# Moving the cached values of a paged attention from page loads to indirect gathers

## The chip, the cores and the metric

The kernel runs on one core of one Trainium2 chip. The metric is device time in microseconds (us) of one execution, the median of the runs of each kernel. The kernel is written by hand for the chip's engines: TensorE (PE in the rows; PEld are its weight loads), VectorE (DVE), ScalarE (ACT), GpSimd (POOL) and SyncE (SP), which only issues transfers and waits. A "q" behind a name (SPq) stands for that engine's instruction queue.

## The reference

The input is 32 sequences of 32 tokens with 512 features. Layer 0 multiplies every sequence by one of 16 matrices and runs a mixture of 16 experts (4 per token) with a shared expert. Layer 1, the part that matters here, is attention over a paged cache, and behind it a linear layer with routed low-rank adapters. The attention, in short:

```python
q = rope(rmsnorm(x @ Wq.T), pos)          # 32 sequences, 32 tokens, 32 heads of 128
k = rope(rmsnorm(x @ Wk.T), pos)          # 8 key heads of 128
v = x @ Wv.T
kc = k_cache[block_table].reshape(32, 512, 8, 128)   # 16 pages of 32 tokens per sequence
vc = v_cache[block_table].reshape(32, 512, 8, 128)
scores = q @ concat([kc, k]).T * scale    # 544 keys; cached ones behind the length are masked
o = softmax(scores) @ concat([vc, v])
return o @ Wo.T
```

The block table is data: which 16 of the 64 pages a sequence uses is known only when the kernel runs. One sequence uses 2 MB of cached keys and 2 MB of cached values in float32.

## The kernel before

The stages follow one another: conditioning and gate, shared expert and routed experts (to about 366 us), gathering of the experts' rows and the value projection, the query and key projections with their rotation (447 to 721 us), attention (721 to 1520 us), the output projection, and the last linear layer.

**Rotation.** Ten blocks of 512 columns (eight of queries, two of keys) are projected for 8 groups of 128 tokens each. ScalarE copies every transposed tile into `stage`, and SyncE stores it to `rope_dram` (L416), 80 stores in all. A tile holds 4 sequences (`BG`), so a store writes 4 x 128 rows of 512 bytes. `rope_dram` lies by block, sequence and feature.

**Attention.** A step is one key head of one sequence with its four query heads; 8 steps are a sequence, 32 steps a group of four sequences (`G` = 8 groups, 256 steps). In step i TensorE transposes the probabilities of step i (L1049, L1050), makes the scores of step i+2 (L1040, L1041), and multiplies the values of step i (L1058, and L1060 for the new tokens). VectorE adds the mask and finds the maximum (L1488), scales by the sum (L1494, L1496) and copies half of the transposed probabilities and the result out of PSUM (L1505, L1509); ScalarE takes the exponential (L751) and copies the other half. Keys and values lie in two slots each (`k_sb`, `v_sb`), one per sequence in turn. TensorE waits for a sequence's keys two steps before its first step and for its values in its first step. The loops over groups are hardware loops: one group an iteration on TensorE and SyncE, two groups on VectorE and ScalarE.

**SyncE's queue.** From sequence 2 on one function loads a sequence; it stands in order of the queue, and each line of it is told in the rows by its number:

```python
def load_sequence(b, j, after):
    pages = page_numbers(b)               # L386: one load of 16 page numbers, 16 register steps
    sp.wait_ge(scores_done, after)        # the scores of the sequence two before are done
    load_new(b, j % 2)                    # L401, L402: rotated queries and new keys
    load_keys(j % 2, pages, 0, NPP)       # L377: 16 pages
    sp.wait_ge(pv_done, after)            # its values were used
    load_new_values(b, j % 2)             # L395
    load_values(j % 2, pages, 0, NPP)     # L372: 16 pages
```

Sequences 0 and 1 are loaded during the rotation (`load_pages`). Each page is 128 KB. A value page goes to 32 partitions in rows of 4 KB, a key page to 128 partitions in rows of 1 KB. At the end of each group ScalarE stores 2 MB of head outputs (`store_heads`).

**GpSimd** rotates half of each head (L556, L558) until 717 us and has nothing to do in the attention. Earlier it gathers rows by indirect transfers: 128 rows of 2 KB for each expert tile (L524), and the experts' results (L544). The small inputs at the start are loaded from its queue too (L502 to L513).

Of the kernel before, what the change touches and what calls it, by code (L numbers as in the profile page):

```python
# [30 lines left out]
I32 = mybir.dt.int32  # L31
# [5 lines left out]
P = 128  # L37
# [46 lines left out]
def build(nc, x, condition, page_table, seqlens, cond_w, gate_wt, gate_bias, experts, k_pages, v_pages, wqkv, wo,  # L84
# [3 lines left out]
    with ctx:  # L88
# [6 lines left out]
        def dram(name, shape):  # L95
            return nc.dram_tensor(name, shape, F32, kind="Internal").ap()
# [3 lines left out]
        x1_dram = dram("x1_dram", (T, H))  # L100
        rope_dram = dram("rope_dram", (NQ_BLK + NK_BLK, NB, D, REP * S))
        vnew_dram = dram("vnew_dram", (T, HK * D))
# [24 lines left out]
        tile_use = sb("tile_use", [1, 2 * TCOL], I32)  # L127
        tiles_end = sb("tiles_end", [1, E], I32)
        small = sb("small", [P, 512])

# [67 lines left out]
        q_sb = [q_all[:, i * NQ_BLK * P:(i + 1) * NQ_BLK * P].rearrange("p (n t) -> p n t", n=NQ_BLK) for i in range(2)]  # L198
        v1_blk = q_all[:, :].rearrange("p (k n) -> p k n", k=KC)
        stage = sb("stage", [P, 2, 512])  # L200
        mask_all = sb("mask_all", [P, 2 * LK])
# [5 lines left out]
        p_sb = [p_all[:, i * LK:(i + 1) * LK] for i in range(RING)]  # L207
        pt_sb = [stage[:, s, :] for s in range(2)]
        ptn_sb = [sb(f"ptn_sb{s}", [P, P]) for s in range(2)]
        negmax = sb("negmax", [P, RING])  # L210
# [67 lines left out]
        dve_step, pool_step, pos_step, pad_zero = sem("dve_step"), sem("pool_step"), sem("pos_step"), sem("pad_zero")  # L278
        scores_seen = sem("scores_seen")

        N_LORA, N_CONST, N_NORM = 6, 7, 5
# [32 lines left out]
        def _(sp):  # L314
# [82 lines left out]
            def load_new(b, slot):  # L397

                rope = (rope_dram[:, b].rearrange("n d t -> d n t") if isinstance(b, int) else
                        rope_dram[:, bass.ds(b, 1)].rearrange("n o d t -> (o d) n t"))  # L400
                sp.dma_start(q_sb[slot][:, :, :], rope[:, 0:NQ_BLK, :]).then_inc(kq_in[slot], DMA)  # L401
                sp.dma_start(k_sb[slot][:, NPP, :].rearrange("p (n t) -> p n t", n=NK_BLK), rope[:, NQ_BLK:ROPE_BLK, :])\  # L402
                    .then_inc(kq_in[slot], DMA)

            def store_rope(n, load=False, prefetch=None, new=False):
# [6 lines left out]
                for g in range(G):  # L412
                    sp.wait_ge(rstage_ready, n * G + (g + 1))
                    dst = (rope_dram[n, g * BG:(g + 1) * BG] if isinstance(n, int) else
                           rope_dram[bass.ds(n, 1), g * BG:(g + 1) * BG].rearrange("o b d t -> (o b) d t"))
                    sp.dma_start(dst.rearrange("b d t -> d b t"),  # L416
                                 stage[:, g % 2, :].rearrange("p (b t) -> p b t", b=BG)).then_inc(rstored[g % 2], DMA)
                    if load and g == KC:
                        load_block(n + (NV_BLK + 2), n * KC + (NV_BLK + 2) * KC)
                    if prefetch is not None:  # L420
                        load_pages(slot, pages, first + (last - first) * g // G, first + (last - first) * (g + 1) // G,
                                   NPP - PPC if slot == 1 else NPP)
                    if new and g == 2:

                        sp.wait_ge(rstored[0], (n * (G // 2) + 1) * DMA)
                        for slot_new in range(2):
                            sp.wait_ge(vstored[slot_new], NV_BLK * G // 2 * DMA)
                        for slot_new in range(2):
                            load_new(slot_new, slot_new)
                            load_new_values(slot_new, slot_new)  # L430
# [14 lines left out]
            def load_sequence(b, j, after):  # L445
# [5 lines left out]
                load_new_values(b, j % 2)  # L451
                load_values(j % 2, pages, 0, NPP)

# [37 lines left out]
        def _(pool):  # L491
# [10 lines left out]
            pool.dma_start(seq_i[:, :], seqlens.to_broadcast([P, NB])).then_inc(norm_in, DMA)  # L502
            pool.dma_start(tokpos[:, :], token_pos).then_inc(norm_in, DMA)
            pool.dma_start(small[:, 128:128 + 2 * D], norms.to_broadcast([P, 2 * D])).then_inc(norm_in, DMA)
            pool.dma_start(freq, inv_freq.to_broadcast([P, HALF])).then_inc(norm_in, DMA)
# [61 lines left out]
            for n in range(NQ_BLK, ROPE_BLK):  # L567
                for g in range(G):
                    rot_second(n * G + g, g, 1)


            pool.wait_ge(lora_in, N_LORA * DMA)
# [271 lines left out]
        def _(pe):  # L844
# [217 lines left out]

            KQ_DMA, V_DMA = (NPP + 2) * DMA, (NPP + 1) * DMA

            def attention_group(g, first=False, final=False):
                for n in range(STEPS):
# [9 lines left out]
                    if hk == 0:  # L1076
                        pe.wait_ge(v_in[j % 2], g * (2 * V_DMA) + (j // 2 + 1) * V_DMA)
                    values(i, n, j % 2, hk, first and n == 0)
# [93 lines left out]
        def _(dve):  # L1172
# [31 lines left out]
            for j in range(BG):  # L1204
                rows = slice(S * j, S * j + S)
                nc.vector.tensor_copy(pos[rows, :], seq_i[rows, :].rearrange("p (g j) -> p g j", j=BG)[:, :, j]).then_inc(pos_step, 1)
            dve.wait_ge(pos_step, BG)
            chain(nc.vector.tensor_scalar(pos, pos, tokpos[:, 0:1], None, ALU.add))
            chain(nc.vector.tensor_tensor(ang, pos.unsqueeze(2).to_broadcast([P, G, HALF]),
                                          freq.unsqueeze(1).to_broadcast([P, G, HALF]), ALU.mult))  # L1210
# [458 lines left out]
```

## Time and profile before

| | |
|---|---|
| median of 3 runs | 1749.16 us (1749.06 to 1752.57) |
| the profiled execution, its own time | 1748.66 us |
| its span in the profile | 1746.9 us |
| TensorE busy | 1568.8 us (90%) |
| VectorE busy | 1138.2 us (65%) |
| ScalarE busy | 754.2 us (43%) |
| GpSimd busy | 296.6 us (17%) |
| attention stage | 721 to 1520 us |

The span leaves out 1.8 us of the execution's own time. Busy shares are averages over stages with different limits, and TensorE's instructions overlap, so a share of 90% does not say that TensorE is at its limit everywhere. The profile's chain of waits goes back from the last instruction, at each step to what released it. "DMA share" is the busy share of the core's 16 transfer engines. "issue" is time in which an engine waited for nothing that the profile shows.

### The profile page before, as it was taken

Reading aid. Unit: us, or ns where it says so; the run is one execution under the profiler, and the core shown is the slowest. Engines: PE = TensorE matmul, PEld = TensorE weight load, DVE = VectorE, ACT = ScalarE, POOL = GpSimd, SP = SyncE. Lnnn points to the kernel's source line nnn. Section 1 sums busy time; section 2 is a strip of 40 time slices with the busy share of each in tenths; the row PEclk is TensorE's granted clock in tenths of the full one; section 3 lists DMA queues with packets and bytes.
Section 4 is the critical chain, followed back from the end, with each engine's and each line's share of the span. In section 5 each row is a group of like instructions: output and inputs, shape, how many; then the busy total and the mean of one; then the engine's idle time right before and its main releaser. Section 6 shows DMA issues by size and latency. Waiting matters only on the chain.

```text
span 1746.9 us, 32988 instructions
## 1 busy us (share of the span) xinstructions
PE 1568.8 (90%) x8710; PEld 1267.3 (73%) x8711; DVE 1138.2 (65%) x2479; ACT 754.2 (43%) x2298; POOL 296.6 (17%) x320
## 2 busy tenths in 40 slices
PE   4999999959999999899798888888898988999999
PEld 3466666648777777688687777777787877778886
DVE  2767767764788888677576666756666666643344
ACT  2135656523556565444343344434444444423331
POOL 3012222243566666300000000000000000020000
PEclk9999999989999999899999999999999999999999
DMA  5333674356433565377687787767777778554421
GB/s 193 131 109 126 224 257 170 102 159 208 131 122 101 161 176 164 102 216 225 182 229 218 215 237 208 241 184 218 236 215 218 227 238 234 144 166 132 132 83 49
DMA packets 247309, 309.29 MB, mean 177 GB/s; under 512 B 25571, under 2 KB 202243, under 8 KB 242452
## 3 DMA queue, kind: packets, MB, share of 16 engines
q1 hardware_dynamic: 229092, 255.94, 49.3%
q10 hardware_dynamic: 10928, 30.54, 4.6%
q0 software_dynamic: 7168, 21.60, 4.3%
q14 instruction: 94, 0.77, 0.2%
q8 instruction: 27, 0.44, 0.1%
HBM read 249.53 MB, written 58.46 MB: 176 GB/s over the span
## 4 chain that ended last, share of the span: by engine, by line
PE 48%; SPq 29%; issue 13%; DVE 5%; ACT 3%; DMA 2%; POOL 1%; DVEq 0%; ACTq 0%; POOLq 0%
SPq L377 11%; SPq L372 10%; SPq L386 5%; PE ps L887 5%; PE ps L985 4%; PE ps L987 4%; PE ps L986 4%; PE ps L1092 3%; PE ps L1093 3%; PE ps L1094 3%; PE ps L911 2%; PE ps L1058 2%; PE ps L913 2%; PE ps L912 2%; PE ps L1009 2%
## 5 line engine op out<-in xcount | busy, mean ns | idle before, releaser
L751 ACT ACTIVATE p_all<-p_all,negmax 128x544 f32<-128x544 f32 x256 | 191.6, 748 | 408.0 <-DVE negmax L1488 407.8
L1058 PEld LDWEIGHTS ps<-stage,cache 128*128 128x128 f32 x2048 | 260.6, 197 | 88.1 <-DMA cache<-in_v_pages 34.2
L1058 PE MATMUL ps<-stage,cache 128*128 128x128 f32 x2048 | 284.7, 284 | 41.3 <-DMA cache<-in_v_pages 24.1
L1488 DVE CUSTOM_DVE_ANT_0 p_all<-ps,mask_all 128x544 f32<-128x544 f32 x256 | 185.4, 724 | 86.0 <-PE ps L1041 67.2
L1040 PE MATMUL ps<-cache,q_all 128*128 128x288 f32 x512 | 176.4, 427 | 51.7 <-DMA cache<-in_k_pages 51.0
L985 PE MATMUL ps<-w_hi,x_hi 128*128 128x512 f32 x384 | 158.7, 413 | 6.1 <-DVE x_lo L1415 5.1
L1041 PE MATMUL ps<-cache,q_all 128*128 128x256 f32 x512 | 158.6, 393 | 0.0
L1049 PE MATMUL ps<-ident,p_all 128*128 128x128 f32 x1024 | 156.3, 276 | 2.3 <-DVE p_all L1496 2.3
L1505 DVE COPY stage<-ps 128x256 f32<-128x256 f32 x256 | 108.5, 424 | 69.9 <-PE ps L1050 63.5
L1341 DVE TENSOR_TENSOR w_lo<-cache,w_hi 128x1024 fp32r<-128x1024 f32 x94 | 114.6, 1220 | 58.5 <-ACT w_hi L612 56.7
L987 PE MATMUL ps<-w_hi,x_lo 128*128 128x512 f32 x384 | 151.0, 393 | 0.0
L986 PE MATMUL ps<-w_lo,x_hi 128*128 128x512 f32 x384 | 150.0, 391 | 0.0
L573 POOL TENSOR_TENSOR cache<-cache 128x4096 f32<-128x4096 f32 x1 | 9.0, 9011 | 817.3 <-DMA cache<-x_dram 817.3
L1496 DVE TENSOR_SCALAR p_all<-p_all,rowsum 128x544 f32<-128x544 f32 x256 | 128.8, 503 | 9.1
L702 ACT ACTIVATE mask_all<-ps 128x128 f32<-128x128 f32 x320 | 84.3, 278 | 115.9 <-PE ps L987 115.8
L1049 PEld LDWEIGHTS ps<-ident,p_all 128*128 128x128 f32 x1024 | 123.0, 144 | 2.8 <-DVE p_all L1496 2.8
L1040 PEld LDWEIGHTS ps<-cache,q_all 128*128 128x128 f32 x512 | 80.6, 198 | 59.9 <-DMA cache<-in_k_pages 55.5
L1041 PEld LDWEIGHTS ps<-cache,q_all 128*128 128x128 f32 x512 | 101.6, 198 | 29.3
L760 ACT ACTIVATE stage<-ps 128x256 f32<-128x256 f32 x256 | 94.3, 368 | 53.0 <-PE ps L1050 46.8
L612 ACT ACTIVATE w_hi<-cache 128x1024 fp32r x94 | 94.3, 1051 | 42.2 <-issue 36.1
L556 POOL TENSOR_TENSOR p_all<-cache,ot_sb 128x256 f32<-128x256 f32 x80 | 88.0, 1101 | 127.2 <-DVE cache L1440 127.2
L1092 PE MATMUL ps<-wo_hi,o_hi 128*128 128x512 f32 x256 | 100.9, 394 | 3.8 <-DVE o_lo L1515 3.8
(226 smaller groups left out, 3056.6 us busy)
## 6 DMA issues: line engine op xcount, KB each, us to landing
cache<-in_k_pages SPq DMA_DIRECT2D x512, 128.0 KB, 2.9
cache<-in_v_pages SPq DMA_DIRECT2D x512, 128.0 KB, 3.5
cache<-in_experts SPq DMA_DIRECT2D x16, 1536.0 KB, 7.3
rope_dram<-stage SPq DMA_DIRECT2D x80, 256.0 KB, 2.5
q_all<-rope_dram SPq DMA_DIRECT2D x32, 512.0 KB, 4.1
arena<-o_dram SPq DMA_DIRECT2D x30, 448.0 KB, 3.9
routed_dram<-arena ACTq DMA_DIRECT2D x47, 256.0 KB, 2.0
wstage<-in_wqkv SPq DMA_DIRECT2D x11, 1024.0 KB, 5.4
```

Of the source, the lines that this page charges most:

```text
L372: sp.dma_start(v_sb[slot][q * PSIZE:(q + 1) * PSIZE, c, :], v_pages[bass.ds(pages[n], 1)].rearrange("o t n -> (o t) n")).then_inc(v_in[slo ...
L377: sp.dma_start(k_sb[slot][:, n, :], k_pages[bass.ds(pages[n], 1)].rearrange("o d n -> (o d) n"))\
L751: nc.scalar.activation(p_sb[n % RING][:, :], p_sb[n % RING][:, :], ACT.Exp, bias=negmax[:, n % RING:n % RING + 1], scale=-1.0, accum_out=r ...
L985: mm(bank(s), x_hi[:, k, group], w_hi[slot][:, k, :], start=k == 0, stop=False)
L986: mm(bank(s), x_hi[:, k, group], w_lo[slot][:, k, :], start=False, stop=False)
L987: last = mm(bank(s), x_lo[:, k, group], w_hi[slot][:, k, :], start=False, stop=k == KC - 1)
L1040: mm(st[:, FIRST:512], q_sb[slot][:, hk, :], keys[:, 0:NPP // 2 + 1], start=True, stop=True)
L1041: last = mm(st[:, 512:FIRST + LK], q_sb[slot][:, hk, :], keys[:, NPP // 2 + 1:], start=True, stop=True)
L1049: transpose(dst, p[:, c * P:(c + 1) * P], ident[:, :])
L1058: mm(bank(6)[:, 0:P], v_sb[slot][:, c, hk * D:(hk + 1) * D], pt_sb[n % 2][:, c * P:(c + 1) * P], start=c == 0, stop=False)
L1092: mm(bank(g), o_hi[s][:, group], wo_hi[s][:, :], start=first, stop=False)
L1488: nc.vector.tensor_tensor_reduce(out=p_sb[n % RING][:, :], in0=ps[n % 2][:, FIRST:FIRST + LK], in1=mask[slot][:, :], scale=1.0, scalar=3.0 ...
```

## The change

GpSimd gets a list of row numbers for every sequence, which VectorE works out once at the start from the page table (page number times 32 plus the token's place in the page). During the attention GpSimd gathers the 512 value rows of a sequence in four indirect transfers of 128 rows of 4 KB. SyncE's 16 value loads per sequence go, from sequence 2 on; sequences 0 and 1 are still loaded by page. `rope_dram` now lies by sequence, feature and block, so that a sequence's queries are one run of 4 KB per partition where they were eight runs of 512 bytes.

```diff
-        rope_dram = dram("rope_dram", (NQ_BLK + NK_BLK, NB, D, REP * S))
+        rope_dram = dram("rope_dram", (NB, D, NQ_BLK + NK_BLK, REP * S))
...
+        value_rows = sb("value_rows", [P, NB * LC], U32)
+        rows_now = sb("rows_now", [P, 2 * LC], U32)
...
+        pages_all = nc.alloc_sbuf_tensor_at("pages_all", [P, NB * NPP], I32, offset=stage_at)
+        pages_f = stage[:, 1, 0:NB * LC]
...
             def load_new(b, slot):
-                rope = (rope_dram[:, b].rearrange("n d t -> d n t") if isinstance(b, int) else
-                        rope_dram[:, bass.ds(b, 1)].rearrange("n o d t -> (o d) n t"))
+                rope = rope_dram[b] if isinstance(b, int) else rope_dram[bass.ds(b, 1)].rearrange("o d n t -> (o d) n t")
...
-                    dst = (rope_dram[n, g * BG:(g + 1) * BG] if isinstance(n, int) else
-                           rope_dram[bass.ds(n, 1), g * BG:(g + 1) * BG].rearrange("o b d t -> (o b) d t"))
-                    sp.dma_start(dst.rearrange("b d t -> d b t"),
+                    dst = (rope_dram[g * BG:(g + 1) * BG, :, n, :].rearrange("b d t -> d b t") if isinstance(n, int) else
+                           rope_dram[g * BG:(g + 1) * BG, :, bass.ds(n, 1), :].rearrange("b d o t -> d b (o t)"))
+                    sp.dma_start(dst,
...
                 load_new_values(b, j % 2)
-                load_values(j % 2, pages, 0, NPP)
...
             pool.dma_start(tokpos[:, :], token_pos).then_inc(norm_in, DMA)
+            pool.dma_start(pages_all[:, :], page_table.to_broadcast([P, NB * NPP])).then_inc(pages_in, DMA)
...
+            def gather_values(b, slot, uses, used):
+                at = value_rows[:, b * LC:(b + 1) * LC] if isinstance(b, int) else value_rows[:, bass.ds(b * LC, LC)]
+                pool.wait_ge(pv_done, used)
+                pool.sem_inc(gather_turn, 1)
+                nc.gpsimd.tensor_copy(rows_now[:, slot * LC:(slot + 1) * LC], at).then_inc(rows_now_ready, 1)
+                pool.wait_ge(rows_now_ready, uses)
+                pool.sem_inc(gather_turn, 1)
+                for c in range(LC):
+                    nc.gpsimd.indirect_dma_start(
+                        out=v_sb[slot][:, c, :], out_offset=None, in_=v_rows,
+                        in_offset=bass.IndirectOffsetOnAxis(ap=rows_now[:, slot * LC + c:slot * LC + c + 1], axis=0))\
+                        .then_inc(gathered_in[slot], DMA)
+            v_rows = v_pages.rearrange("g t n -> (g t) n")
+            pool.wait_ge(value_rows_ready, 1)
+            with pool.Fori(0, G - 1) as g:
+                for j in range(BG):
+                    gather_values(g * BG + (j + 2), j % 2, g * BG + (j + 1), g * STEPS + (j + 1) * HK)
+            for j in range(BG - 2):
+                gather_values((G - 1) * BG + j + 2, j, (G - 1) * BG + j + 1, (G - 1) * STEPS + (j + 1) * HK)
...
                     if hk == 0:
-                        pe.wait_ge(v_in[j % 2], g * (2 * V_DMA) + (j // 2 + 1) * V_DMA)
+                        pe.wait_ge(v_in[j % 2], g * (2 * DMA) + (j // 2 * DMA + V_FIRST))
+                        if not first or j >= 2:
+                            pe.wait_ge(gathered_in[j % 2], (g * 2 + j // 2) * (LC * DMA))
...
             chain(nc.vector.tensor_scalar(pos, pos, tokpos[:, 0:1], None, ALU.add))
+            dve.wait_ge(pages_in, DMA)
+            by_chunk = pages_all[:, :].rearrange("p (n q) -> p n q", q=PPC)
+            for q in range(PPC):
+                rows = slice(q * PSIZE, (q + 1) * PSIZE)
+                nc.vector.tensor_copy(pages_f[rows, :], by_chunk[rows, :, q]).then_inc(rows_made, 1)
+            dve.wait_ge(rows_made, PPC)
+            chain(nc.vector.tensor_scalar(pages_f, pages_f, float(PSIZE), tokpos[:, 0:1], ALU.mult, ALU.add))
+            nc.vector.tensor_copy(value_rows[:, :], pages_f).then_inc(value_rows_ready, 1)
```

## Rows read from the trace of the kernel before

**Rows 1.** The page's chain that ended last, by line, shares of the span.
```profile
SPq L377 11%; SPq L372 10%; SPq L386 5%; PE ps L887 5%; PE ps L985 4%; PE ps L987 4%; PE ps L986 4%; PE ps L1092 3%; PE ps L1093 3%; PE ps L1094 3%; PE ps L911 2%; PE ps L1058 2%; PE ps L913 2%; PE ps L912 2%; PE ps L1009 2%
```

**Rows 2.** Timeline of SP's queue in one group: start us, us, instructions, count.
```profile
952.57 8.08 SPq L377 DMA_DIRECT2D cache<-in_k_pages  x16
...
961.30 7.60 SPq L372 DMA_DIRECT2D cache<-in_v_pages  x16
...
1021.57 12.74 SPq L377 DMA_DIRECT2D cache<-in_k_pages  x16
```

**Rows 3.** Chain of waits in order of time, same group: start us, us, what.
```profile
946.04 0.98 SPq L386
...
951.36 0.41 SPq L401
...
1042.44 4.43 issue
```

**Rows 4.** Windows: two early sequences and one later group of four.
```profile
core 0: us, PE busy (x) PEld busy (x) DVE busy (x) ACT busy (x) POOL busy (x), PEclk, DMA share, GB/s
749.00:770.35 21.35, 21.03 (x152) 18.63 (x153) 16.48 (x50) 10.32 (x32) 0.00 (x0) 1.00 0.69 193
...
791.71:813.06 21.35, 21.03 (x153) 18.64 (x153) 16.48 (x50) 10.31 (x32) 0.00 (x0) 1.00 0.83 235
...
1017.30:1118.80 101.50, 88.20 (x609) 77.82 (x608) 66.68 (x199) 41.71 (x130) 0.00 (x0) 0.97 0.77 218
```

**Rows 5.** Timeline of PE in that stage, instructions with idle time before them.
```profile
995.90 1.16 PE L1058 MATMUL ps<-stage,cache 128*128 128x128 f32 x8 [1.63 <-DMA cache<-in_v_pages]
...
1014.67 1.13 PE L1058 MATMUL ps<-stage,cache 128*128 128x128 f32 x8 [0.41 <-issue]
...
1020.14 1.13 PE L1058 MATMUL ps<-stage,cache 128*128 128x128 f32 x8 [2.65 <-DVE stage L1505]
...
1037.38 0.75 PE L1040 MATMUL ps<-cache,q_all 128*128 128x288 f32 x2 [2.42 <-DMA cache<-in_k_pages]
```

**Rows 6.** Timeline of PE, last group: steps 230 and 255.
```profile
1447.07 1.64 PE L1058 MATMUL ps<-stage,cache 128*128 128x128 f32 x8
...
1519.48 1.13 PE L1058 MATMUL ps<-stage,cache 128*128 128x128 f32 x8 [0.67 <-ACT ptn_sb L761]
```

**Rows 7.** Line L377, key pages: from issue to landing.
```profile
DMA to landing us min/median/max: 2.0/2.9/8.5
```

**Rows 8.** Windows while SP issues keys, values, and keys beside a store.
```profile
953.00:960.60 7.60, 7.46 (x56) 6.50 (x54) 5.92 (x19) 3.62 (x13) 0.00 (x0) 1.00 1.01 306
...
984.50:991.00 6.50, 6.50 (x47) 5.51 (x44) 4.97 (x16) 3.21 (x11) 0.00 (x0) 1.00 1.02 246
...
1021.00:1031.00 10.00, 10.00 (x76) 8.99 (x74) 7.71 (x25) 5.07 (x16) 0.00 (x0) 1.00 0.96 341
```

**Rows 9.** Lines L524 and L544, GpSimd's gathers of 128 rows: ns, then landing.
```profile
L524 POOL DMA_INDIRECT arena<-y_dram,tile_tok x47: 961/970/1767, 98.0 to 347.2; - x47
...
DMA to landing us min/median/max: 3.2/3.9/8.1
...
L544 POOL DMA_INDIRECT cache<-routed_dram,slot_u x32: 942/1024/1408, 368.7 to 410.2; - x32
...
DMA to landing us min/median/max: 3.5/4.6/6.4
```

**Rows 10.** Timeline of one step of attention: VectorE's scaling, TensorE's use.
```profile
735.41 0.50 DVE L1496 TENSOR_SCALAR p_all<-p_all,rowsum 128x544 f32<-128x544 f32 x1
...
736.60 0.47 PEld L1049 LDWEIGHTS ps<-ident,p_all 128*128 128x128 f32 x4
```

**Rows 11.** Line L1381 (VectorE, ns): beside GpSimd's rotation, then beside gathers.
```profile
L1381 DVE TENSOR_TENSOR w_lo<-wstage,w_hi x44: 676/791/1208, 359.2 to 683.2; 128x512 fp32r<-128x512 f32 x44
L1381 DVE TENSOR_TENSOR w_lo<-q_all,w_hi x4: 682/684/685, 369.0 to 370.8; 128x512 fp32r<-128x512 f32 x4
```

**Rows 12.** Timeline at the start: a load from GpSimd, VectorE's first gate work.
```profile
14.98 0.54 POOL L504 DMA_DIRECT2D small<-in_norms  x1
...
48.83 0.29 DVE L1246 TENSOR_TENSOR small<-small,gbias 128x128 f32<-128x128 f32 x1 [18.03 <-ACT small L588]
```

More of the change, by code:

```diff
@@ L199, in build @@
         v1_blk = q_all[:, :].rearrange("p (k n) -> p k n", k=KC)
+        stage_at = nc.sbuf_base
         stage = sb("stage", [P, 2, 512])
@@ L279, in build @@
         scores_seen = sem("scores_seen")
+        pages_in, rows_made, value_rows_ready, rows_now_ready = map(sem, ("pages_in", "rows_made", "value_rows_ready", "rows_now_ready"))
+        gathered_in = [sem(f"gathered_in{s}") for s in range(2)]
         N_LORA, N_CONST, N_NORM = 6, 7, 5
@@ L1061, in values @@
                     .then_inc(pv_done, 1)
-            KQ_DMA, V_DMA = (NPP + 2) * DMA, (NPP + 1) * DMA
+            KQ_DMA, V_FIRST = (NPP + 2) * DMA, (NPP + 1) * DMA
             def attention_group(g, first=False, final=False):
```

## The prediction

> **What bounds the kernel now.** I read the page's chain of waits by line first: its three longest entries are not on a compute engine but on SyncE's queue, the key pages, the value pages and the page numbers, 26% of the span together [rows 1]. All three belong to the attention, so the question is how the attention's 799 us are made up. The timeline of SP's queue answers it. In one sequence SyncE issues 16 key pages in 8.08 us and 16 value pages in 7.60 us [rows 2], and in front of them it spends 951.36 - 946.04 = 5.3 us on page numbers [rows 3]. From the first page number (946.04) to the last value page (961.30 + 7.60) it takes 22.9 us, and the queue has no wait in it. At the end of a group the loop's way back costs 4.43 us [rows 3], and once a group the keys take 12.74 us instead of 8.08 [rows 2]. Four sequences make 4 x 22.9 + 4.4 + 4.7 = 100.7 us, and a group takes 101.5 [rows 4]. SyncE's issuing is the pace of the attention.
>
> What would be the pace without it? The first group still runs on pages loaded ahead. I cut windows at the start of the value product of step 7 and of every eighth step behind it: two of these sequences take 21.35 us each, with TensorE busy 21.03 and its clock at 1.00 [rows 4]. Here TensorE is the limit, at 2.67 us a step. Later it idles in front of the first key and the first value product of a sequence, and the releaser is a page transfer (2.42 and 1.63 us) [rows 5]. So 101.5 us is paid for 4 x 21.35 = 85.4 us of TensorE's work.
>
> **The change part by part.**
>
> *Value loads leave SyncE.* A sequence costs SyncE 961.30 - 946.04 = 15.3 us instead of 22.9, and 19.7 us where the loop turns. Both lie under TensorE's 21.35. The sequence with slow keys may need 4.7 us more, 24.4 if it is also the turning one, and is then 3.0 us late. The keys have room for it: from their release to their use there is a sequence of TensorE's time, and issue plus the longest landing is 8.08 + 8.5 = 16.6 us [rows 2, 7], which leaves 4.7.
>
> *Gathers on GpSimd.* The trace has gathers of 128 rows, but of 2 KB: 0.97 and 1.02 us on GpSimd by the median, 1.77 at the longest, landing in 3.9 and 4.6 us, at the longest 8.1 [rows 9]. For rows of 4 KB I take 1.02 to 1.77 us each, so 4.1 to 7.1 us for four, and up to 8.1 us of landing: 15.2 us at worst. GpSimd starts when the values of the sequence two before were used, and the new ones are wanted one sequence later, 21.35 us. The cover is TensorE's work on the sequence between; it is gone when a gather takes over (21.35 - 8.1) / 4 = 3.3 us. What queues behind the waits on GpSimd is only the next sequence's gathers and, after the attention, one addition. Price in the sum: nothing.
>
> *The transfers themselves.* A group moves 218 GB/s x 101.5 us = 22.1 MB, 5.5 MB a sequence, with the transfer engines 77% busy [rows 4], that is 19.5 us busy per sequence. That is under 21.35, but not by much. Value pages run at 246 GB/s with the engines full, keys with queries and new keys at 306, and keys beside the store of head outputs at 341 [rows 8]. At 246 for everything a sequence needs 22.5 us, 1.1 over TensorE; at 306 it needs 18.1. A gather writes all 128 partitions where a value page wrote 32, and the queries come in runs of 4 KB instead of 512 bytes, so I take the upper end: covered. The early sequence that needed 235 GB/s was served without a wait of TensorE [rows 4].
>
> The Trainium skill's page "DMA: Bandwidth & Descriptors", section "Issuing engines are not separate DMA queues", says that transfers started by several engines share the same 16 transfer engines and that a second issuer saves only issue time. By it the gain ends where those engines are full, which is the second rival below; the issue time that it calls usually small is 7.60 us of 22.9 here.
>
> *Rotated heads by sequence.* The 80 stores keep their size and their runs of 512 bytes; only the pitch in DRAM changes, and a tile's buffer is used again two tiles later, so I cost it at nothing. Landing later by more than those two tiles would stop ScalarE in the rotation. The loads of queries lose small pieces; they lie under TensorE too.
>
> *The start.* One more load on GpSimd's queue, 0.54 us as its neighbours [rows 12], delays the loads behind it. On VectorE four copies, a multiply-add and a cast of 128 columns are added, some 1.7 us by six times the 0.29 us of its neighbour on 128 columns [rows 12]; VectorE idles 18.03 us before its first gate work [rows 12], which hides them. The added 256 KB at 246 GB/s [rows 8] are 1 us of transfer beside the small weights that TensorE waits for at the start: 0 to 1, I take 0.5.
>
> *The sum.* From 749.00, the value product of step 7, to that of step 255 there are 31 sequences: 31 x 21.35 = 661.9, so 1410.9. Turning VectorE's and ScalarE's loops shows as 1020.14 - 1014.67 = 5.5 us for one step of 2.67 [rows 5], 2.8 more; they turn twice, 5.6. TensorE's own loop turns in between; I take the 0.41 of the bare issue gap [rows 5] for five turns, 2. The last group has work of the output projection in it: steps 230 to 255 took 1519.48 - 1447.07 = 72.4 us [rows 6] where 25 x 2.67 = 66.7 are clean, and some of the 5.7 is the clock recovering behind a key wait, so I take 5. Step 255 then starts at 1410.9 + 5.6 + 2 + 5 = 1423.5 instead of 1519.48: 96.0 us less. With 0.5 for the start, and 2 us for single late keys where the head outputs are stored (0 to 8), the execution's own 1748.66 us becomes 1748.7 - 96.0 + 0.5 + 2 = 1655.2 us. That execution is 0.5 us under the runs' median of 1749.16, so I forecast 1655. From the other side, six looped groups lose 101.5 - 85.4 = 16.1 us each, 97.
>
> **The rivals.**
>
> *VectorE and the gathers hold each other up.* L1496 reads and writes SBUF at 544 columns in 0.50 us, and ends at 735.91, 0.69 us before TensorE needs it [rows 10]. If a gather kept it waiting, the wait would go through the maximum and the exponential into the next step, and TensorE never catches up. 120 gathers of 1.02 us in steps of 2.67 meet a start of L1496 in 38% of cases, 46 times. Between nothing (the 0.69 us take it up) and the whole 1.02 us, that is 0 to 47 us, in the middle 23: 1678. Against it: VectorE's subtraction on 512 columns took 682 to 685 ns beside gathers, but up to 1208 beside GpSimd's rotation [rows 11]. That op reads two tiles, though, and L1496 one. The Trainium skill's page "SBUF — State Buffer", section "SBUF: two separate sides", says that a VectorE op that uses both of its port pairs and a GpSimd op exclude each other for a whole instruction. By that rule this rival comes true, at up to 1702; no gather in this trace ran beside such an op.
>
> *The transfer engines become the bound.* They are full whenever SyncE issues [rows 8]. If everything ran at 246 GB/s, 22.5 us a sequence would be the pace: 30 x 1.1 = 34 us more, 1689. Middle 1672. For it: 77% busy now becomes over 90% in the shorter time. Against it: 341 GB/s where three streams ran together [rows 8].
>
> *The gathers become the bound, and the kernel slower.* If each gather had to land before the next is made, four at the longest landing of 8.1 us would take 32.4 us a sequence against 101.5 / 4 = 25.4 now: 30 x 7.0 = 210 us more, about 1959. It decides from 25.4 / 4 = 6.3 us a gather. Against it: a median of 1.02 us on GpSimd with a landing of 4.6, so the next is issued long before the last has landed [rows 9].
>
> *Nothing moves.* If SyncE were fast only as the transfer engines let it, taking loads from it would give nothing: 1749. That needs a ceiling of 218 GB/s; 306 and 341 were reached [rows 8].
>
> **How the numbers follow.** TensorE's pace with little left over, 1655 (1647 to 1664): 0.64. VectorE held up, 1678 (1661 to 1702): 0.17. Transfers, 1672 (1655 to 1689): 0.13. Gathers as the bound: 0.03. Nothing moves: 0.02. Something still better: 0.01. The low end, 1647, leaves out the start, the late keys and the extra of the last group. The high end, 1687, holds about two thirds of the second case and nearly all of the third; with the first that is some 0.87, and I go no wider. Less than 0.2% (3.5 us) could not be told from no change. Faster 0.95, within 0.2% 0.02, slower 0.03.
>
> **What would show it.** Right: SyncE's lines gone from the chain, which runs through TensorE; SyncE waiting for scores in nearly every sequence; sequences of 21.4 us in the middle groups; gathers of 1.0 to 1.8 us; transfer engines 80 to 90% busy. Wrong: L1496 longer than 0.50 us or starting late beside gathers; TensorE waiting for the gathered values or for keys in every sequence; gathers of over 3.3 us; a rotation stage longer than before.

## The result, and the profile after

The changed kernel takes 1663.15 us (median of 4 runs, 1658.78 to 1665.23) against 1750.87 for the kernel before (4 runs, 1749.06 to 1752.87). The ratio is 0.9493, with a 95% interval from 0.9474 to 0.9513. The forecast was 1655.0, in a range of 1647 to 1687: the sign and the place are as forecast, the time is 8 us over. The profiled execution took 1658.78 us, with a span of 1656.7.

The chain that ended last, by engine and by line, answers to [rows 1]:

```profile
PE 84%; issue 5%; DVE 4%; ACT 3%; DMA 2%; SPq 1%; POOL 1%; ACTq 0%; DVEq 0%; POOLq 0%
PE ps L1086 15%; PE ps L1068 7%; PE ps L1077 7%; PE ps L1069 7%; PE ps L915 5%; PE ps L1013 4%; PE ps L1015 4%; PE ps L1014 4%; PE ps L1122 4%; PE ps L1123 4%; PE ps L1124 4%; PE ps L1088 3%; PE ps L939 2%; PE ps L941 2%; PE ps L940 2%
```

SyncE's queue has fallen from 26% in three lines to 1%, and the attention's products on TensorE stand in its place. The value product that was L1058 is L1086 now. SyncE's timeline shows why (start, us, instruction; it answers to [rows 2, 3]):

```profile
870.18 0.34 SPq L407 DMA_DIRECT2D q_all<-rope_dram  x1
...
871.23 8.53 SPq L384 DMA_DIRECT2D cache<-in_k_pages  x16
879.96 0.33 SPq L402 DMA_DIRECT2D wstage<-vnew_dram  x1
891.64 0.35 SPq L407 DMA_DIRECT2D q_all<-rope_dram  x1
```

From 870.18 to 880.29 SyncE issues a sequence's loads. The 11.35 us behind that hold the page numbers, which took 5.3 before [rows 3], and a wait. What SyncE's queue waited for between 770 and 1340 us (us in total, times, longest):

```profile
SPq L407 <- PE ps L1069: 161.4, 26, 11.8
```

It waited 26 times for TensorE's scores, 6.2 us in the mean. In the same stage of the kernel before (770 to 1440 us) its queue shows no wait at all.

TensorE's products over steps 8 to 255, grouped by line, with the idle time in front of them and its releasers at the end of the row:

```profile
L1086 PE MATMUL ps<-stage,cache 128*128 128x128 f32 x1923 | 261.5, 279 | 25.8 <-issue 15.5 <-DVE stage L1543 8.5 <-ACT ptn_sb L789 1.7
L1068 PE MATMUL ps<-cache,q_all 128*128 128x288 f32 x476 | 155.7, 409 | 0.0
```

No page transfer and no gather is among the releasers. Before, keys and values were what ended TensorE's idle time [rows 5]. What is left is 15.5 us of bare issue gaps, 0.41 in nearly every sequence, and 8.5 us behind VectorE's copy L1543.

Windows of the attention, from one value product to another (columns as in [rows 4]): an early sequence, one beside the store of head outputs, a clean one, a clean group of four, the sequence in which VectorE's and ScalarE's loops turn, and the last group.

```profile
747.01:768.37 21.36, 21.03 (x153) 18.65 (x153) 16.49 (x50) 10.31 (x32) 4.34 (x5) 1.00 0.72 233
811.07:832.66 21.59, 21.18 (x152) 18.65 (x153) 16.38 (x50) 10.35 (x32) 3.95 (x5) 1.00 0.94 324
854.12:875.57 21.45, 21.04 (x152) 18.63 (x153) 16.40 (x50) 10.30 (x32) 4.40 (x5) 1.00 0.75 234
897.03:982.94 85.91, 84.26 (x608) 74.56 (x609) 65.60 (x197) 41.23 (x128) 17.15 (x20) 1.00 0.78 258
982.94:1011.07 28.13, 23.98 (x153) 21.21 (x153) 16.31 (x50) 10.42 (x32) 3.95 (x5) 0.88 0.76 253
1336.20:1429.67 93.47, 85.07 (x600) 74.82 (x601) 67.39 (x196) 43.31 (x130) 12.69 (x15) 0.98 0.61 200
```

A clean group takes 85.91 where the later group of [rows 4] took 101.50. Two places are expensive: the turn of the loops, 28.13 us for one sequence, and the last group, 93.47. TensorE's timeline at these two places and at the end (answers to [rows 5, 6]):

```profile
982.94 1.13 PE L1086 MATMUL ps<-stage,cache 128*128 128x128 f32 x8 [0.41 <-issue]
...
989.49 2.05 PE L1086 MATMUL ps<-stage,cache 128*128 128x128 f32 x8 [3.73 <-DVE stage L1543]
...
1356.91 1.82 PE L1086 MATMUL ps<-stage,cache 128*128 128x128 f32 x8 [2.25 <-issue]
...
1429.67 1.13 PE L1086 MATMUL ps<-stage,cache 128*128 128x128 f32 x8 [0.67 <-ACT ptn_sb L789]
```

The first product behind each of the two gaps takes 2.05 and 1.82 us instead of 1.05 to 1.13: it runs at a lower granted clock, 0.50 and 0.53 in the 3.6 us from the start of each. Step 255 starts at 1429.67 instead of 1519.48. From step 7 to step 255 the attention takes 682.66 us where it took 770.48, which is 87.8 less; the medians of the runs differ by 87.7. All of the gain is here. The forecast had 674.5 for this stretch and 2 more for late keys, so 6.2 of the 8 us that it missed are here. The other 2 are not assigned: the profiled execution lies 4.4 us under the median, and executions differ by as much ahead of the attention (g_again, below).

The gathers and VectorE's scaling, both in ns (minimum, median, maximum), with the gathers' time from issue to landing between them; they answer to [rows 9, 10]:

```profile
L587 POOL DMA_INDIRECT cache<-in_v_pages,rows_now x120: 933/940/1189, 749.7 to 1389.2; - x120
...
DMA to landing us min/median/max: 5.0/7.0/15.1
...
L1534 DVE TENSOR_SCALAR p_all<-p_all,rowsum x256: 502/503/696, 724.7 to 1427.0; 128x544 f32<-128x544 f32 x128
```

### The profile page after: what moved, and what is told of

It is laid out like the page before. It is cut to its first block, busy times and chain, and to the rows that moved or that the text cites. A ratio compares the mean times of both kernels' runs of the same rounds, so it can differ in the third digit from the quotient of the medians.

```text
span 1656.7 us, 32336 instructions
## 1 busy us (share of the span) xinstructions
PE 1544.6 (93%) x8710; PEld 1248.1 (75%) x8711; DVE 1137.0 (69%) x2485; ACT 754.0 (46%) x2298; POOL 425.0 (26%) x471
## 4 chain that ended last, share of the span: by engine, by line
PE 84%; issue 5%; DVE 4%; ACT 3%; DMA 2%; SPq 1%; POOL 1%; ACTq 0%; DVEq 0%; POOLq 0%
PE ps L1086 15%; PE ps L1068 7%; PE ps L1077 7%; PE ps L1069 7%; PE ps L915 5%; PE ps L1013 4%; PE ps L1015 4%; PE ps L1014 4%; PE ps L1122 4%; PE ps L1123 4%; PE ps L1124 4%; PE ps L1088 3%; PE ps L939 2%; PE ps L941 2%; PE ps L940 2%
## 5 line engine op out<-in xcount | busy, mean ns | idle before, releaser
L1086 PEld LDWEIGHTS ps<-stage,cache 128*128 128x128 f32 x2048 | 251.2, 193 | 74.5 <-DVE stage L1543 27.6
L1086 PE MATMUL ps<-stage,cache 128*128 128x128 f32 x2048 | 278.7, 279 | 26.1 <-issue 15.9
L1068 PE MATMUL ps<-cache,q_all 128*128 128x288 f32 x512 | 169.2, 412 | 0.7 <-ACT stage L745 0.7
L1069 PE MATMUL ps<-cache,q_all 128*128 128x256 f32 x512 | 153.8, 382 | 0.0
L1543 DVE COPY stage<-ps 128x256 f32<-128x256 f32 x256 | 108.3, 423 | 66.1 <-PE ps L1078 58.1
L587 POOL DMA_INDIRECT cache<-in_v_pages,rows_now x120 | 122.8, 1023 | 54.0 <-issue 29.2
L1534 DVE TENSOR_SCALAR p_all<-p_all,rowsum 128x544 f32<-128x544 f32 x256 | 129.2, 505 | 9.1
L583 POOL COPY rows_now<-value_rows 128x4 uint32 (+1 forms) x30 | 5.6, 185 | 491.3 <-PE ps L1088 491.3
L1069 PEld LDWEIGHTS ps<-cache,q_all 128*128 128x128 f32 x512 | 98.4, 192 | 27.6
L788 ACT ACTIVATE stage<-ps 128x256 f32<-128x256 f32 x256 | 94.2, 368 | 25.6 <-PE ps L1078 16.6
```

Source lines behind the costliest of these rows:

```text
L587: nc.gpsimd.indirect_dma_start(out=v_sb[slot][:, c, :], out_offset=None, in_=v_rows, in_offset=bass.IndirectOffsetOnAxis(ap=rows_now[:, sl ...
L1068: mm(st[:, FIRST:512], q_sb[slot][:, hk, :], keys[:, 0:NPP // 2 + 1], start=True, stop=True)
L1069: last = mm(st[:, 512:FIRST + LK], q_sb[slot][:, hk, :], keys[:, NPP // 2 + 1:], start=True, stop=True)
L1086: mm(bank(6)[:, 0:P], v_sb[slot][:, c, hk * D:(hk + 1) * D], pt_sb[n % 2][:, c * P:(c + 1) * P], start=c == 0, stop=False)
L1534: nc.vector.tensor_scalar(p_sb[n % RING][:, :], p_sb[n % RING][:, :], rowsum[:, n % RING:n % RING + 1], None, ALU.mult).then_inc(p_ready, 1)
```

## The experiments

Each ratio is to the kernel before, run beside it on the same chip. "Attention" is the time from the value product of step 7 to that of step 255 in the profile of each kernel.

| kernel | median us | ratio (95%) | attention us |
|---|---|---|---|
| before | 1750.87 | | 770.48 |
| changed | 1663.15 | 0.9493 (0.9474 to 0.9513) | 682.66 |
| g_again | 1662.33 | 0.9499 (0.9474 to 0.9524) | 682.45 |
| g_old_rope | 1660.01 | 0.9484 (0.9468 to 0.9499) | 682.67 |
| p_new_rope | 1746.99 | 0.9984 (0.9971 to 0.9996) | 769.07 |
| p_half_numbers | 1683.39 | 0.9615 (0.9599 to 0.9631) | 703.80 |
| g_one | 1656.30 | 0.9466 (0.9446 to 0.9487) | 680.23 |
| g_seven | 1665.82 | 0.9522 (0.9489 to 0.9556) | 686.34 |
| g_unroll | 1650.75 | 0.9435 (0.9408 to 0.9463) | 668.79 |
| g_unroll_v | 1657.44 | 0.9463 (0.9435 to 0.9491) | 678.54 |
| g_unroll_s | 1665.63 | 0.9504 (0.9473 to 0.9535) | 685.70 |
| g_mask | 1652.57 | 0.9449 (0.9424 to 0.9474) | 675.70 |
| g_heads | 1660.16 | 0.9485 (0.9459 to 0.9510) | 679.57 |
| g_all | 1636.31 | 0.9342 (0.9319 to 0.9365) | 657.19 |

### Was SyncE's issuing the pace? (p_half_numbers)

```diff
-                at = ptab[0:1, b * NPP:(b + 1) * NPP] ...
-                return nc.values_load_multi_w_load_instructions(at, engines=[mybir.EngineType.SP], ...)[1]
+                at = ptab[0:1, b * NPP:b * NPP + NPP // 2] ...
+                return 2 * list(nc.values_load_multi_w_load_instructions(at, engines=[mybir.EngineType.SP], ...)[1])
```

> The kernel before, in which SyncE loads only 8 page numbers of a sequence and uses each twice: half the pages are the wrong ones, the number and the bytes of the transfers are the same. If SyncE's issuing is the pace, the 8 register steps saved (about 0.25 us each, 2.0 us a sequence) come straight off: 30 sequences x 2.0 = 60 us, 1690 us (1680 to 1700). If the transfer engines are the pace, and SyncE only as fast as they let it, the time stays at 1749 (1745 to 1752). If SyncE's page numbers are hidden by anything else it stays too.

It took 1683.39 us, 67 less, with the same number of transfers and bytes. SyncE's timeline in one sequence:

```profile
951.61 0.40 SPq L401 DMA_DIRECT2D q_all<-rope_dram  x1
...
961.23 7.63 SPq L372 DMA_DIRECT2D cache<-in_v_pages  x16
971.83 0.40 SPq L401 DMA_DIRECT2D q_all<-rope_dram  x1
```

Between the last value page (961.23 + 7.63) and the next sequence lie 2.97 us, and 5.3 were spent there before [rows 3]. A sequence takes 20.2 us of the queue instead of 22.9, the 2.7 less come off the end, and TensorE now idles for a page only now and then. SyncE's issuing was the pace; "nothing moves" and transfer engines as the limit of the kernel before are both excluded.

### Does the new layout do any of it? (g_old_rope, p_new_rope)

Both exchange the lines of the change on `rope_dram`, the first back in the changed kernel, the second alone into the kernel before:

```diff
-        rope_dram = dram("rope_dram", (NB, D, NQ_BLK + NK_BLK, REP * S))
+        rope_dram = dram("rope_dram", (NQ_BLK + NK_BLK, NB, D, REP * S))
```

> The changed kernel with one part undone: the rotated heads lie in DRAM by block again, so that a sequence's queries come in eight runs of 512 bytes per partition instead of one of 4 KB. If TensorE sets the pace of the attention and the gathers did it all, the time is that of the changed kernel, 1659 to 1667 us: the packets that come back are under TensorE's work. If the layout carries part of the gain, because small pieces hold up the transfer engines, it is slower: the attention moves about 8 times 128 small pieces more for each sequence, and I would expect at least 10 us more (1673 or over), with TensorE waiting for keys in the trace.

> The kernel before with only the new layout of the rotated heads. If SyncE's issuing is what an attention sequence costs (22.9 us in its queue, no wait), the layout takes no instruction from it: 1747 to 1752 us. If the small pieces slowed the transfers and these slowed SyncE's issuing, key and value issue get shorter than 8.08 and 7.60 us and the time falls, by up to 0.5 us a sequence or 15 us (1735).

With the old layout the changed kernel's attention takes 682.67 us, the same to 0.01. In the kernel before, where SyncE is the pace, the new layout gives 0.16% (0.04 to 0.29%), some 3 us, of which the attention's profile shows 1.4; the rest is not assigned. The layout is worth nothing in the changed kernel.

### What do the gathers cost? (g_one, g_seven)

```diff
-                for c in range(LC):
+                for c in range(1):          # g_one
...
+                for c in range(3 if more else 0):      # g_seven, behind the four
+                    nc.gpsimd.indirect_dma_start(
+                        out=arena[:, 10240 + (slot * 3 + c) * 1024:10240 + (slot * 3 + c + 1) * 1024], ...
```

> The changed kernel with one gather of 128 rows instead of four for each sequence from the third on: three quarters of those sequences' cached values are left out (old contents of the buffer are used), 1.5 MB less of some 5 MB moved per sequence. If TensorE is the pace, as the profile of the changed kernel says, the time stays at 1658 to 1667 us. If the transfer engines still hold something up, or GpSimd's gathers cost VectorE its turn at SBUF (my first rival: 46 meetings of up to 1.02 us), it gets faster: by the 8 us that the prediction missed, to about 1652 to 1656, or by more.

> The changed kernel with seven gathers for each sequence from the third to the one before the last two, instead of four: the three more bring the same rows once more into a part of the buffer that nothing reads. A sequence then moves some 6.6 to 7.1 MB, 310 to 330 GB/s at 21.46 us. If the ceiling of the transfer engines is above that (341 GB/s were seen beside a store), the time is that of the changed kernel, 1658 to 1667. If they saturate below it, as the price of 246 GB/s for everything in my rival has it, a sequence takes up to 7.0 MB / 0.246 = 28 us and the kernel 1663 + 26 x 7 = 1845 us; at 306 GB/s 23 us and about 1700. VectorE's turn at SBUF is tested with it: L1534 stays at 0.50 us if gathers do not hold it up.

g_one's median, 1656.30, is below the 1658 to 1667 that was expected with TensorE as the pace, and its attention does not say why: with a quarter of the gathers the attention is 2.4 us shorter, of the 6.9 by which the medians differ; the rest is not assigned. With seven gathers in place of four the attention is 3.7 us longer. Sequences in the middle are not touched by either: 21.46 us with one gather, with four and, but for a few, with seven. Four groups of g_seven together, and its scaling on VectorE:

```profile
811.00:918.50 107.50, 104.68 (x758) 92.62 (x757) 81.37 (x242) 50.77 (x159) 35.98 (x40) 1.00 0.95 329
...
L1539 DVE TENSOR_SCALAR p_all<-p_all,rowsum x256: 502/503/558, 725.2 to 1431.1; 128x544 f32<-128x544 f32 x128
```

The window holds five sequences at 329 GB/s, with the transfer engines 95% busy and TensorE not held up; in the changed kernel the same five need 271. So the 246 GB/s of value pages [rows 8] was not a ceiling, and the gathers are nowhere near being the bound.

The few us that g_one does gain come out of the last group, 89.86 us instead of 93.47. ScalarE's timeline there, first of the changed kernel, then of g_one (L795 stores 2 MB of head outputs, L800 loads them for the projection once they have landed):

```profile
1342.74 0.35 ACTq L795 DMA_DIRECT2D o_dram<-acc  x1
...
1355.11 0.42 ACTq L800 DMA_DIRECT2D arena<-o_dram  x1
...
1356.28 0.38 ACT L788 ACTIVATE stage<-ps 128x256 f32<-128x256 f32 x1 [2.36 <-issue]
```

```profile
1344.20 0.35 ACTq L795 DMA_DIRECT2D o_dram<-acc  x1
...
1354.59 0.45 ACTq L800 DMA_DIRECT2D arena<-o_dram  x1
...
1355.76 0.38 ACT L788 ACTIVATE stage<-ps 128x256 f32<-128x256 f32 x1 [0.39 <-issue]
```

In the changed kernel that store lands 12.3 us after its issue, at about 1355.0, and ScalarE stands waiting for it in front of the copy L788 that TensorE needs. In g_one it lands in 7.3, and before, its landing took 8.6 to 9.0. The window in which it runs has the transfer engines full:

```profile
1343.00:1355.00 12.00, 11.66 (x84) 10.12 (x82) 9.45 (x29) 5.62 (x18) 0.94 (x1) 1.00 0.99 365
```

So the second rival, the transfer engines, is real in one place of the kernel, and there it costs 3.6 us in this execution. It is not a fixed price: in g_again the store also lands in 12.3 us, and the sequence behind it takes 23.32 us instead of 25.01, 2.0 over 21.35.

### Where most of the missing time is: the turn of the loops (g_unroll, g_unroll_v, g_unroll_s)

```diff
-            with dve.Fori(0, (G - 2) // 2) as h:
+            for h in range((G - 2) // 2):          # VectorE: g_unroll, g_unroll_v
...
-            with act.Fori(0, (G - 2) // 2) as h:
+            for h in range((G - 2) // 2):          # ScalarE: g_unroll, g_unroll_s
```

> The changed kernel with VectorE's and ScalarE's loops over groups of the attention written out. Theory: the two turns of these loops cost TensorE 6.7 and 3.1 us in the profile of the changed kernel (idle, and then matmuls at the lower clock), so 6 to 10 us less: 1652 to 1656. Rival: the instructions of six groups written out have to be fetched, and what the turn cost comes back as such waits: no change or slower.

> The changed kernel with VectorE's attention loop alone written out, ScalarE's left as a loop. In the turns of the changed kernel VectorE sat idle 4.33 and 3.41 us without a wait that the profile shows, ScalarE 2.84 and 3.08. If VectorE is the later one, as the chain has it (TensorE waits for L1543), most of the gain of both written out (13.8 us of the attention) stays away only by what ScalarE's 3 us still cost: 3 to 8 us less than the changed kernel. If the two cost equally and lie beside each other, nothing is won: 1662.

> The changed kernel with ScalarE's attention loop alone written out, VectorE's left as a loop. If VectorE's turn is the later one, it still sets the pace and the time stays within 3 us of the changed kernel's 1662. If ScalarE's turn sets it, it falls by 6 to 12 us.

With both loops written out the attention is 13.7 to 13.9 us shorter, and the median 11.6 under that of g_again beside it. Nothing was paid for the longer code. Up to the last group a sequence now takes 21.35 us, as in the first group (one takes 21.56), though TensorE's own loop still turns once a group: the 0.11 us by which the looped sequences were longer came from VectorE's loop (g_unroll_v has 21.35 too, g_unroll_s 21.46). TensorE at the same turn when VectorE's loop alone, and when ScalarE's alone is written out:

```profile
990.93 2.05 PE L1086 MATMUL ps<-stage,cache 128*128 128x128 f32 x8 [3.49 <-ACT ptn_sb L789]
```

```profile
995.47 2.05 PE L1086 MATMUL ps<-stage,cache 128*128 128x128 f32 x8 [3.43 <-DVE stage L1543]
```

The gap is nearly the same, only the name behind it changes. The two engines turn side by side, and taking one turn away leaves the other: alone, ScalarE's gives nothing, and VectorE's 4 us, most of it those 0.11 us.

The Trainium skill's page "Runtime: NRT & Kernel Launch", section "Instruction fetch mechanics", says that a taken branch whose target is not among the instructions on hand stalls the engine until they are fetched, and that this is one reason why kernels prefer full unrolling. The runs fit it: at that turn VectorE sat 4.33 us and ScalarE 2.84 without a wait that the profile shows, and both gaps are gone when the loops are written out. That it is the fetch itself no run here shows.

### What the same places still hold (g_heads, g_mask, g_all)

```diff
-                if n in (5, 7):
-                    first_heads((n - 5) // 2)        # ScalarE
...
+                if j == 0:                           # SyncE, between its last two sequences
+                    for s in range(2):
+                        sp.wait_ge(o_stored[s], 4 * DMA)
+                    for h in range(2):
+                        sp.dma_start(o_raw[h]..., o_dram[0:G - 1, :, h, :]...).then_inc(head_in[h], DMA)
+                        sp.dma_start(wo_raw[h], wo[:, h, :]).then_inc(head_in[h], DMA)
```

> The changed kernel with the four first transfers of the output projection issued by SyncE between its last two sequences instead of by ScalarE in steps 5 and 7 of the last group. Theory: ScalarE's issuing (2.36 us in the first of the two steps) holds up the copy of the probabilities and with it TensorE (2.25 us idle, then a lower clock), so 3 to 5 us less: 1656 to 1660. Rival: the last keys on SyncE's queue get late by the four issues, or the stall is only moved: no change.

The last group takes 89.44 us instead of 93.47, and the attention 2.9 to 3.1 less. The store still lands in 12.4 us, but it is SyncE that waits for it now, and the sequence behind it takes 21.38 us instead of 25.01: ScalarE's wait was the cost. The medians show 2.2 with overlapping intervals: the profile tells what the runs alone don't.

```diff
-                        if hka == 0:
-                            make_mask(g * BG + ja, ja % 2)
+                        if hka == 0:
+                            dve.wait_ge(mask_ready, g * BG + (ja + 1))
+                        if hka == 4 and not (final and ja == BG - 1):
+                            make_mask(g * BG + (ja + 1), (ja + 1) % 2)
```

> The changed kernel with the mask of a sequence made half a sequence earlier on VectorE, without a wait right behind it. Theory: what makes a sequence of TensorE 21.35 us and not 8 x 2.58 = 20.64 is VectorE's late copy of the probabilities one step behind the mask (0.42 us idle, and what follows), so some 0.7 us of each of 31 sequences comes back: about 20 us less, 1640 us. Rival: the 0.42 us are TensorE's own waits for transfers at the start of a sequence, or the mask only moves its cost to another step: no change, 1658 to 1665.

It took 9.8 us off g_again's median, half of what was expected: sequences of 21.07 instead of 21.46. The bare issue gap in front of one step a sequence was indeed the mask's. But the mask's 0.50 us has to go somewhere on VectorE, and the step after it is now 2.77 us instead of 2.58, with others of 2.65 and 2.67.

> The changed kernel with three edits together: mask earlier, VectorE's and ScalarE's attention loops written out, first head transfers on SyncE. By themselves the three took 9.8, 11.6 and 2.2 us off the median of the changed kernel run beside them. In the attention of the profiles (value product of step 7 to that of step 255) they took 6.9, 13.8 and 3.0 off 682.6. If they add up and nothing new becomes late: 682.6 - 13.8 - 3.0 - 31 x 0.3 for the mask in sequences without a loop turn = 656, so 1662 - 26 = 1636 us (1630 to 1642). Rival: at 20.8 us a sequence the transfer engines, or SyncE with 15.3 us and keys that land late, set the pace: 1643 or over, with TensorE waiting for keys or gathered values.

It took 1636.31 us, and the attention 657.2, against 1636 and 656 expected. Its value product over 556 us of the middle groups, with the idle time in front of it in the last column, and a window of the same stretch:

```profile
L1091 PE MATMUL ps<-stage,cache 128*128 128x128 f32 x1697 | 228.2, 277 | 0.4
...
771.61:1328.00 556.39, 555.96 (x4018) 493.12 (x4018) 436.35 (x1295) 272.55 (x844) 118.80 (x135) 1.00 0.79 260
```

TensorE is busy in 555.96 of 556.39 us: here it really sets the pace alone. This kernel beats both, at 0.9342 of the time before.

### How far one profile goes (g_again)

> The changed kernel once more, as it is, as the base for the three kernels beside it on the same chip: 1658 to 1665 us. With the layout undone it took 1657.87 to 1662.81, so its first runs of 1658.78 to 1665.23 should be repeated. Its spread may come from the clock after TensorE's stalls at the turn of VectorE's and ScalarE's loops; then two profiles differ in that stretch.

The attention repeats to 0.2 us (682.66 and 682.45), and yet the two spans are 1656.7 and 1665.8. The difference lies ahead of it: step 7's value product starts at 747.01 and at 756.16. In the eleven profiles of kernels that make the row numbers at the start it lies between these two, 750.2 in the mean; the three of kernels with the old front part have 749.00 to 749.92. One place of several is an early product, in the changed kernel and in g_again (ns, minimum, median, maximum):

```profile
L893 PE MATMUL ps<-arena,cache x64: 179/263/375, 38.4 to 47.5; 128*128 128x16 f32 x64
```

```profile
L893 PE MATMUL ps<-arena,cache x64: 180/374/376, 40.0 to 50.9; 128*128 128x16 f32 x64
```

The expectation that the spread comes from the loop turns was wrong in the main: they differ by 6.67 + 3.12 against 5.21 + 5.96 us only.

## Why the prediction was right, and where it was wrong

- **SyncE as the pace of the kernel before, and TensorE behind it at 21.35 us a sequence**: right. p_half_numbers shows the first. For the second, g_unroll has 21.35 in every group up to the last, but for one sequence. Not all of the 21.35 is TensorE's: 0.3 were VectorE's mask (g_mask, 21.07).
- **The turn of the loops, 5.6 + 2 us**: mis-sized. The six looped groups take 525.1 us where 6 x 85.4 = 512.4 are clean: 12.7 instead of 7.6 (14.2 in g_again). The 2.8 us of a turn were read from a single turn, a gap of 2.65 us [rows 5] behind which the granted clock stayed at 1.00. In the changed kernel the first gap is 3.73 us, and behind it the granted clock is 0.50, the 1.2 GHz level (the window below). That makes 6.67 us (28.13 - 21.46) for the first turn, and 3.12 for the second, with a gap of 2.79 and the clock at 1.00. Neither size is fixed: g_again has gaps of 2.97 and 3.76, and p_new_rope, where SyncE is still the pace, 3.80 and 3.90. What sets the gap, and whether the clock falls behind it, the runs do not show. The 2 us for TensorE's own loop were wrong in kind: it costs nothing, and 24 x 0.11 = 2.6 come from VectorE's loop.
- **The last group, 5 us**: mis-sized. It takes 93.47 - 85.4 = 8.1. What the prediction read as the output projection's work is there: the third sequence takes 25.87 us (25.86 before), 4.5 over 21.35. What it left out is the first, 25.01, 3.7 over, with ScalarE's wait for a store that lands in 12.3 us. The prediction costed loads at more crowded transfer engines but not this store, which was out of sight in the profile before: it landed in 8.6, with an 8.47 us wait for keys behind it.
- These two terms, 12.7 + 8.1 = 20.8 instead of 12.6, are the 8.2 us that the attention's 682.7 has over 674.5.
- **Late keys, 2 us**: none, which gives 2 of those 8.2 us back. No key wait is left on TensorE; even the sequence beside the store took 21.59.
- **The start, 0.5 us**: not to be told, with executions 9 us apart there. The loads and VectorE's six operations lie where the prediction put them (22.07 to 23.81, behind 20.68 us of idle time).
- **Rotated heads by sequence, nothing**: right; the rotation's stores land in 2.3/2.5/6.3 us (minimum, median, maximum) against 2.3/2.5/5.8, and g_old_rope has the same attention.
- **Gathers**: 0.93 to 1.19 us on GpSimd, 0.94 by the median, just under the 1.02 to 1.77 that was taken. Their landing was underrated: 7.0 us by the median and 15.1 at the longest, against 4.6 and 8.1. GpSimd starts its fourth gather 5.2 us after the release (1034.14 to 1039.33); with the longest landing behind it that is 20.3 us, about 1 us short of the 21.46 of cover.
- **Rival one, VectorE and the gathers hold each other up**: excluded. VectorE's scaling keeps its median of 503 ns with four gathers (L1534) and with seven (L1539), and a sequence takes 21.46 us with one gather as with four.
- **Rival two, the transfer engines**: nothing in the steady groups, 3.6 us in the last one. They are 78% busy in a clean group, a little under the 80 to 90% forecast. **Gathers as the bound** and **nothing moves**: excluded.

The window behind the first turn (columns as in [rows 4]):

```profile
989.40:993.00 3.60, 3.52 (x16) 3.48 (x17) 1.49 (x5) 0.84 (x2) 0.83 (x1) 0.50 0.98 289
```

## What to carry to other kernels

When the bound of a stage moves to another engine, the price of every interruption has to be read again: a loop turn or a late store that was covered by a long wait costs its whole gap, and the lower clock if it falls, once that wait is gone. Read such a price from more than one instance: the gap of one loop turn was 2.38 to 3.90 us over these traces. A stretch of the same trace in which the new bound already rules (here the first group, with pages loaded ahead) gave the new pace well, 21.35 us against 21.46, but only for what happens in that stretch: the 0.11 came with a loop that it does not have. List what happens outside it, turns, stores and last rounds, and give each its own row.

## What the runs showed of the hardware

GpSimd is the one that gives way. GpSimd's four gathers of one sequence, and VectorE's scaling in the same window of the changed kernel:

```profile
1035.13 1.19 POOL L587 DMA_INDIRECT cache<-in_v_pages,rows_now  x1 [0.81 <-POOL rows_now L583]
1036.63 0.94 POOL L587 DMA_INDIRECT cache<-in_v_pages,rows_now  x1 [0.31 <-issue]
1037.87 1.15 POOL L587 DMA_INDIRECT cache<-in_v_pages,rows_now  x1 [0.30 <-issue]
1039.33 0.94 POOL L587 DMA_INDIRECT cache<-in_v_pages,rows_now  x1 [0.30 <-issue]
```

```profile
1034.99 0.50 DVE L1534 TENSOR_SCALAR p_all<-p_all,rowsum 128x544 f32<-128x544 f32 x1
...
1037.71 0.50 DVE L1534 TENSOR_SCALAR p_all<-p_all,rowsum 128x544 f32<-128x544 f32 x1
...
1040.29 0.50 DVE L1534 TENSOR_SCALAR p_all<-p_all,rowsum 128x544 f32<-128x544 f32 x1
```

The first and third gather start during a scaling and take 0.2 us longer; the second and fourth meet none. Over the whole attention the 59 gathers that overlap a scaling take 1.11 us in the mean, the other 61 take 0.94; of the scalings that start inside a gather (7 here, 25 in g_seven) one took 0.70 us, the others at most 0.56. The Trainium skill's page "DMA: Bandwidth & Descriptors", section "SWDGE vs HWDGE vs iDMA", says that VectorE, in its two-port modes, locks GpSimd out while that writes a transfer's descriptors; the trace fits it, with 0.17 us a meeting; that this scaling runs in such a mode no run here shows. The rule that the prediction weighed, that the later of the two is blocked for the other's whole instruction, did not come true for VectorE: 32 such starts should have held it up until the gather's end, by up to 0.94 us each. And there were 7 of them in the changed kernel, not the 46 that chance would give. The gathers are released by a step of TensorE and so meet VectorE's steps at much the same place each time, which may be why; no run tests it.
